# First-layer logit offsets on VectorE, fewer zero products at the head, a stationary-weight third attention for one graph, new orders

## Chip, cores and metric

The kernel runs on all 8 cores of one Trainium2 chip. Each core computes four of the 32 graphs; no core waits for another. The metric is the device time of one launch in microseconds, set by the slowest core.

## The reference

A graph has 256 nodes with 128 features and a dense 0/1 adjacency. Four layers follow each other; each adds its input and normalises over the features:

```
x = layernorm(x + L0(x, adj))   # 8-head attention: logit = q_i + k_j, leaky_relu 0.01, masked softmax, projection, sigmoid
x = layernorm(x + L1(x, adj))   # adj @ x + (1 + eps) x, 128 -> 256 relu -> 128
x = layernorm(x + L2(x, adj))   # adj @ x + eps x, 128 -> 512, rmsnorm, silu -> 128
x = layernorm(x + L3(x, adj))   # 4-head attention: logit = e_i + e_j, leaky_relu 0.2, masked softmax, heads of 32
```

All arithmetic that the change touches is float32. A float32 product is two passes on TensorE, so a trace counts two instructions for each.

## The kernel before

**Stages.** The program works through graphs 0 to 3, and inside each through layers that the code calls 0, 1, 2 and 3. The layers of different graphs are interleaved. Before that, weights are folded: fold_qk (L431 to L440) multiplies the per-head feature weights by the query and key vectors, sixteen passes with only two columns each; fold_values (L451 to L458) folds the value weights with the output projection, sixteen passes of 128 columns; fold_bias does so for the bias.

**Attention.** A softmax weight exp(leaky_relu(q_i + k_j)) is made of exponentials of q and k alone. rows (L477 to L487) makes all query and key logits of a graph as rows, three copies of the queries and one of the keys. key_max (L892 to L897, VectorE) takes the largest key of each head. offsets (L489 to L500, TensorE) turns that into a column of shifts next to the rows in the same bank: one small product with signs, and in layer 0 a second with const_signs for the constant part. logits (L899 to L907, VectorE) adds the column to the rows and clamps. ScalarE then takes the exponential (L697), split (GpSimd or VectorE) cuts the float32 row into three bfloat16 parts, spread (L508) copies a head's row over 128 partitions by a product with ones, edges (L725, ScalarE) makes the edge weights Wt, weights (L960, VectorE) applies the mask. attend (L538) holds Wt stationary and streams the values with a column of ones (129 columns). The last layer's attend3 (L613 to L625) holds the values stationary and streams Wt3 (256 columns), which gives the transposed result; ScalarE copies it out (out3_T), turn_out3 turns it with four transposes, and normalise3 (L1050 to L1061, VectorE) divides by the sums.

**Order.** What runs when is written out by hand in ORDER (L52 to L106): one string for each engine with entries graph:step/part. Each engine works through its string; semaphores make it wait for what it needs, in order. The eight banks of PSUM go round in the order of TensorE's string (plan_banks, L259): a step claims its bank when the last holder has been read. A step may be listed for VectorE or for GpSimd (split, limits, residual0, bias1, bias2), since both define it.

**Zero products.** HEAD_FILLERS (L122) products of zeros, 512 bfloat16 columns wide, run on TensorE before anything else (L650). FILLERS (L118) names steps that run some more when they claim their bank (L475). Nothing reads them:

```
FILLERS = """
    0:fold_qk=3 0:rows0=2 2:turn_K3=5"""
HEAD_FILLERS = 9
```

**Loads.** All loads stand on SP's queue from the start: the fold weights in two halves, graph 0's transposed x, the projection weights (fpw), then the rest.

## Time and profile before

| | |
|---|---|
| median of 3 runs | 135.87 us (135.84 to 135.87) |
| time of the profiled execution | 135.84 us |
| its span on the slowest core (3) | 134.1 us |
| spans of the other cores | 131.5 to 133.8 us |
| TensorE busy on core 3 | 122.3 us, 91% |
| VectorE busy | 114.7 us, 86% |
| ScalarE busy | 92.0 us, 69% |
| GpSimd busy | 53.4 us, 40% |

The span runs from a core's first to its last instruction; the time of the execution is 1.74 us longer than the slowest span. Views of the trace show core 3 where no other core is named. PE is TensorE's products, PEld its weight loads, DVE VectorE, ACT ScalarE, POOL GpSimd.
### The profile page before, as it was taken

What the parts mean: (1) busy time and instruction counts of PE and PEld (TensorE: products, weight loads), DVE (VectorE), ACT (ScalarE), POOL (GpSimd) and SP (SyncE); (2) the same over time, 40 slices, a digit from 0 to 9 for tenths busy, and PEclk for the clock granted to TensorE, in tenths of its full rate; (3) what the DMA queues carried; (4) which work ended last, traced back from release to release, by engine and by line L of the source; (5) the groups of instructions that cost most, each with busy time, mean ns of one, the idle gap of its engine ahead of it and who ended that gap; (6) DMA issues with size and microseconds to landing.
All of it is one profiled execution on the core that took longest, in us unless ns stands there. A gap on an engine that the chain in (4) does not pass through costs nothing.

```text
span 134.1 us, 2700 instructions; the slowest of 8 cores (131.5 to 134.1 us)
## 1 busy us (share of the span) xinstructions
PE 122.3 (91%) x787; PEld 91.5 (68%) x787; DVE 114.7 (86%) x387; ACT 92.0 (69%) x223; POOL 53.4 (40%) x95
## 2 busy tenths in 40 slices
PE   6999999999999999999999999999998897888710
PEld 2389564679579975999898978777686754645210
DVE  6736279997999999999999989589789997999991
ACT  4002279999999889969832596765699678999300
POOL 2000408406003892095076276914341634182341
PEclk9995599999999999999999999999999999999985
DMA  4699971000000000000000000000000000001012
GB/s 128 178 287 232 329 234 45 5 0 0 2 0 5 0 0 0 7 0 2 0 5 0 0 0 0 10 0 0 0 0 0 0 5 0 0 0 39 7 39 78
DMA packets 4574, 5.49 MB, mean 41 GB/s; under 512 B 336, under 2 KB 3920, under 8 KB 4560
## 3 DMA queue, kind: packets, MB, share of 16 engines
q1 hardware_dynamic: 4560, 5.32, 13.8%
q8 instruction: 7, 0.11, 0.3%
q14 instruction: 7, 0.06, 0.1%
HBM read 4.79 MB, written 0.52 MB: 40 GB/s over the span
## 4 chain that ended last, share of the span: by engine, by line
PE 79%; DVE 8%; ACT 7%; issue 3%; POOLq 1%; DVEq 0%; POOL 0%; ACTq 0%
PE bank L538 22%; PE bank L525 11%; PE bank L550 6%; PE bank L577 5%; DVE Wt L960 3%; ACT Wt L725 3%; PE bank L486 3%; PE bank L650 3%; PE bank L508 3%; PE bank L622 3%; PE bank L568 3%; PE bank L594 3%; PE bank L456 3%; PE bank L559 3%; PE bank L475 2%
## 5 line engine op out<-in xcount | busy, mean ns | idle before, releaser
L725 ACT ACTIVATE Wt<-bank,minus_E,E 128x256 f32<-128x256 f32 x96 | 46.1, 578 | 0.4 <-PE bank L508 0.2
L960 DVE SCALAR_TENSOR_TENSOR Wt<-Wt,E,limit 128x256 f32<-128x256 f32 x96 | 44.3, 524 | 0.1
L538 PE MATMUL bank<-G,Wt 128*128 128x129 f32 x256 | 31.8, 276 | 0.0
L538 PEld LDWEIGHTS bank<-G,Wt 128*128 128x128 f32 x256 | 30.3, 191 | 1.6 <-issue 1.1
L525 PE MATMUL bank<-Wp,xT 128*128 128x512 f32 x32 | 16.8, 624 | 0.0
L982 DVE SCALAR_TENSOR_TENSOR zsum<-bank,rden,zsum 128x128 f32<-128x128 f32 x56 | 15.5, 343 | 0.3
L1159 POOL TENSOR_TENSOR row_R<-row_R 40x256 f32<-40x256 f32 (+1 forms) x6 | 4.7, 787 | 18.6 <-ACT row_R L697 18.6
L681 ACT COPY G<-bank 128x512 f32<-128x512 f32 x16 | 9.4, 602 | 2.1 <-PE bank L525 2.0
L508 PE MATMUL bank<-row_R,select 72*128 72x256 bf16 x48 | 9.1, 277 | 0.7 <-POOL row_R L1162 0.6
L622 PE MATMUL bank<-Wt,V 128*64 128x256 f32 x64 | 9.2, 390 | 0.2 <-DVE Wt L960 0.2
L1127 POOL TENSOR_TENSOR x_twice<-zsum,x_twice 128x256 f32<-128x256 f32 x3 | 3.1, 1030 | 14.6 <-ACT zsum L742 14.6
L737 ACT ACTIVATE x<-x_twice,shift,rstd_T 128x128 f32<-128x128 f32 x8 | 3.5, 486 | 7.4 <-POOL shift L1150 7.4
L594 PEld LDWEIGHTS bank<-late_sb,silT 128*128 128x128 f32 x64 | 7.5, 191 | 1.2 <-issue 1.2
L594 PE MATMUL bank<-late_sb,silT 128*128 128x128 f32 x64 | 8.0, 278 | 0.3 <-ACT silT L681 0.3
L577 PE MATMUL bank<-late_sb,agg2T 128*128 128x512 f32 x16 | 8.3, 599 | 0.0
L508 PEld LDWEIGHTS bank<-row_R,select 72*128 72x128 bf16 x48 | 4.4, 98 | 4.9 <-issue 4.0
L659 ACT COPY Wp<-bank 128x512 f32<-128x512 f32 x2 | 1.2, 586 | 9.2 <-PE bank L456 9.2
L622 PEld LDWEIGHTS bank<-Wt,V 128*64 128x64 f32 x64 | 5.1, 136 | 3.2 <-DVE Wt L960 1.3
L525 PEld LDWEIGHTS bank<-Wp,xT 128*128 128x128 f32 x32 | 5.5, 199 | 1.8 <-issue 1.4
L1104 POOL TENSOR_TENSOR own<-adjT,own_share 128x256 f32<-128x256 f32 x8 | 5.9, 752 | 1.7 <-PE bank L550 1.7
L906 DVE TENSOR_SCALAR logs<-bank 104x256 f32<-104x256 f32 (+1 forms) x8 | 3.9, 484 | 3.0 <-PE bank L499 2.8
L550 PE MATMUL bank<-own,x 128*128 128x128 f32 x32 | 6.1, 278 | 0.0
(143 smaller groups left out, 239.7 us busy)
## 6 DMA issues: line engine op xcount, KB each, us to landing
adjT<-adjT SPq DMA_DIRECT2D x4, 256.0 KB, 10.0
late_sb<-late SPq DMA_DIRECT2D x1, 833.0 KB, 12.2
rows_sb<-row_pack SPq DMA_DIRECT2D x1, 704.0 KB, 10.4
xT<-xT SPq DMA_DIRECT2D x4, 128.0 KB, 6.9
fpw_sb<-fpw SPq DMA_DIRECT2D x1, 512.0 KB, 7.1
x_in<-x SPq DMA_DIRECT2D x4, 128.0 KB, 11.3
out<-x SPq DMA_DIRECT2D x4, 128.0 KB, 1.8
fold_sb<-fold SPq DMA_DIRECT2D x1, 320.0 KB, 3.4
```

Of the source, the lines that this page charges most:

```text
L508: mm = pe.matmul(out_bank[:, k * N:(k + 1) * N], select[:, h:h + 1].broadcast_to([QROWS, P]), upper_half(row_R[s][g % 2][:, :]), start=Tru ...
L525: pe.matmul(out_bank[:, :], xT[g][:, m * P:(m + 1) * P], Wp[:, 512 * half:512 * half + 512], start=True, stop=True).then_inc(sig.val_done, 1)
L538: mm = pe.matmul(out_bank[:, k:k + GV], Wt[p][:, m, h, n * P:(n + 1) * P], G[p][:, m, h, :], start=m == 0, stop=m == NB - 1)
L550: mm = pe.matmul(out_bank[:, n * P:(n + 1) * P], src[g % 2][:, m, :], block_mn, start=m == 0, stop=m == NB - 1)
L577: pe.matmul(out_bank[:, :], agg2T[g % 2][:, b * P:(b + 1) * P], W21, start=True, stop=False)
L594: mm = pe.matmul(out_bank[:, b * P:(b + 1) * P], silT[g % 2][:, b, j, :], W22[:, j, :], start=j == 0, stop=j == HID2 // P - 1)
L622: mm = pe.matmul(out_bank[k * HALF:(k + 1) * HALF, c * N:(c + 1) * N], V3[g % 2][:, m, h, :], Wt3[g % 2][:, m, h, :], start=m == 0, stop=m ...
L681: nc.scalar.copy(dst, src).then_inc(ready, 1)
L725: nc.scalar.activation(weight_buffer[s][p][:, m, h, :], bank(g, f"spread{s}", c)[:, k * N:(k + 1) * N], ACT.Relu, scale=E[s][p][:, m, h:h ...
L960: nc.vector.scalar_tensor_tensor(out=w, in0=w, scalar=E2[s][p][:, m, h:h + 1], in1=limit[g][:, m, :], op0=ALU.add, op1=ALU.min).then_inc(s ...
L982: nc.vector.scalar_tensor_tensor(out=zsum[p][:, n, :], in0=products[n][:, h - lo, 0:P], scalar=rden[p][:, n, h:h + 1], in1=(x_bias if h == ...
L1104: last = nc.gpsimd.tensor_tensor(own[g % 2][:, :, :], diagonal(g), own_share[:, layer, :].unsqueeze(1).broadcast_to([P, NB, P]), ALU.add)
```

## The change

- The first layer's offsets leave TensorE. offsets0 is a step of four small instructions on one column: the negated maximum for the key rows, the maximum plus the constant for each of the three query parts, into a tile offset0 in SBUF. The step is defined for ScalarE and for VectorE; the order lists it for VectorE, for all four graphs. The last layer's offsets stay on TensorE.
- HEAD_FILLERS goes from 9 to 4; the five zero products at fold_qk and rows0 and the five at graph 2's turn_K3 go; 3, 5 and 3 stand at graph 2's values3, graph 1's attend3 and graph 2's turn_out3.
- For graph 3 attend3 holds Wt3 stationary and streams the values with their column of ones (33 columns), and normalise3 reads its bank; out3_T and turn_out3 of graph 3 are gone. Its edge weights come head by head, not block by block.
- New orders. From VectorE to GpSimd: split0 and limits of graph 1, bias1 of graphs 1 and 2, bias2 of graph 3. From GpSimd to VectorE: limits of graph 2, residual0 of graphs 2 and 3, bias2 of graphs 1 and 2. SP's order is unchanged.

The core of the diff, the orders cut to their beginnings and ends:

```diff
+GV3 = D3 + 1
-DIRECT = ()
+DIRECT = (3,)
     tensor="""
-        0:fold_qk 0:fold_qk3 0:rows0 0:fold_values/1 0:offsets0 0:fold_values/0 0:turn_K0 1:rows0 0:values/2 1:offsets0
-        0:values/1 0:spread0/0 2:rows0 0:spread0/1 0:fold_bias 0:values/0 0:values/3 1:values/0 2:offsets0 1:values/3
...
-        2:spread3/1 2:values3 3:values3 2:spread3/0 3:turn_K3 1:attend3 3:spread3/0 1:turn_out3 2:attend3 3:spread3/1
-        2:turn_out3 3:attend3 3:turn_out3""",
+        0:fold_qk 0:fold_qk3 0:rows0 0:fold_values/1 1:rows0 0:fold_values/0 0:turn_K0 0:values/2 0:fold_bias
+        0:spread0/0 2:rows0 0:values/0 0:spread0/1 0:values/1 0:values/3 1:values/0 1:values/3 3:rows0 0:spread0/2
...
+        0:turn_out3 2:turn_K3 3:rows3 2:values3 3:offsets3 2:spread3/1 2:spread3/0 1:attend3 3:values3 3:spread3/0
+        3:turn_K3 3:spread3/1 1:turn_out3 2:attend3 2:turn_out3 3:attend3""",
     scalar="""
-        0:value_weights/1 0:exponentials0 0:value_weights/0 0:factors0 0:values/2 1:exponentials0 0:values/1 0:edges0/0
...
+        0:value_weights/1 0:exponentials0 0:factors0 1:exponentials0 0:value_weights/0 0:values/2 0:edges0/0 0:edges0/1
+        0:values/0 0:values/1 0:values/3 0:bias_high 1:values/0 1:values/3 0:edges0/2 0:edges0/3 1:factors0
...
+        3:factors3 3:edges3/0 2:out3_T 3:values3 3:edges3/1""",
     vector="""
-        0:qk_weights 0:bias_terms/0 0:kmax0 0:bias_terms/1 0:logits0 0:bias_terms/2 0:qk3_weights 0:limits 1:kmax0
-        1:logits0 0:bias_terms/3 1:split0 2:kmax0 0:bias0 1:limits 0:weights0/0 2:logits0 0:weights0/1 0:weights0/2
...
+        0:qk_weights 0:kmax0 0:offsets0 0:bias_terms/0 0:bias_terms/1 0:bias_terms/2 0:qk3_weights 0:logits0 0:limits
+        0:bias_terms/3 1:kmax0 1:offsets0 1:logits0 2:kmax0 0:bias0 2:offsets0 2:logits0 0:weights0/0 0:weights0/1
+        3:kmax0 3:offsets0 2:limits 0:weights0/2 3:logits0 0:weights0/3 0:head_sum/0 0:head_sum/1 1:weights0/1
...
+        2:weights3/0 0:norm/F 1:normalise3 3:weights3/0 1:moments/F 2:normalise3 3:weights3/1 2:residual3 1:norm/F
+        2:moments/F 3:normalise3 3:residual3 3:moments/F 2:norm/F 3:norm/F""",
     gpsimd="""
-        0:split0 0:x_terms 2:limits 1:x_terms 0:bias_rest 2:split0 0:residual0 0:own_terms 0:rsqrt/T 3:split0 2:x_terms
...
+        0:split0 1:split0 1:limits 0:x_terms 1:x_terms 0:bias_rest 0:own_terms 2:split0 0:residual0 3:split0 0:rsqrt/T
+        3:limits 2:x_terms 0:bias1 1:rsqrt/T 1:own_terms 3:x_terms 1:bias1 0:rsqrt/C 2:rsqrt/T 1:rsqrt/C 2:own_terms
...
-    0:fold_qk=3 0:rows0=2 2:turn_K3=5"""
+    2:values3=3 1:attend3=5 2:turn_out3=3"""
-HEAD_FILLERS = 9
+HEAD_FILLERS = 4
...
-    claims = [step for step in program("tensor") if not step[1].startswith("offsets")]
+    claims = [step for step in program("tensor") if step[1] != "offsets3"]
...
-        signs, const_signs = sb("signs", [KROW + H0, KROW + H0]), sb("const_signs", [KROW + H0, KROW + H0])
+        offset0 = two("offset0", [KROW + H0, 1])
+        signs = sb("signs", [KROW + H3, KROW + H3])
...
-                def offsets(g, s):
-
-                    keys, h = slice(KROW, KROW + heads[s]), heads[s]
-                    column = bank(g, f"rows{s}")[:, N:N + 1]
+                def offsets3(g):
+
+                    keys = slice(KROW, KROW + H3)
                     pe.wait_ge(sig.own_share_ready, 1)
-                    pe.wait_ge(sig.kmax_done[s], g + 1)
-                    mm = pe.matmul(column[0:KROW + h, :], signs[keys, 0:KROW + h], kmax[s][g % 2][keys, :],
-                                   start=True, stop=s == 3)
-                    if s == 0:
-                        pe.wait_ge(sig.qk_ready, 1)
-                        mm = pe.matmul(column[0:KROW + h, :], const_signs[keys, :], qk_const[keys, :], start=False, stop=True)
-                    mm.then_inc(sig.offset_done[s], 1)
+                    pe.wait_ge(sig.kmax_done[3], g + 1)
+                    pe.matmul(bank(g, "rows3")[0:KROW + H3, N:N + 1], signs[keys, :], kmax[3][g % 2][keys, :],
+                              start=True, stop=True).then_inc(sig.offset_done[3], 1)
...
+                    if g in DIRECT:
+                        for h in range(H3):
+                            pe.wait_ge(sig.weight_ready[3], part_count("vector", "weights", 3, g, h))
+                            for n in range(NB):
+                                k = (n * H3 + h) * GV3
+                                for m in range(NB):
+                                    mm = pe.matmul(out_bank[:, k:k + GV3], Wt3[g % 2][:, m, h, n * P:(n + 1) * P],
+                                                   V3[g % 2][:, m, h, 0:GV3], start=m == 0, stop=m == NB - 1)
+                        mm.then_inc(sig.direct_done, 1)
+                        return
...
-                        dve.wait_ge(sig.offset_done[s], g - 1)
+                        dve.wait_ge(sig.logits_ready[s], g - 1)
...
+                def offsets0(g):
+
+                    p, keys = g % 2, slice(KROW, KROW + H0)
+                    dve.wait_ge(sig.kmax_done[0], g + 1)
+                    dve.wait_ge(sig.qk_ready, 1)
+                    if g >= 1:
+                        dve.wait_ge(sig.offset_done[0], g)
+                    nc.vector.tensor_scalar(offset0[p][keys, 0:1], kmax[0][p][keys, 0:1], -1.0, None, ALU.mult)
+                    for part in range(PARTS):
+                        last = nc.vector.tensor_scalar(offset0[p][part * QUAD:part * QUAD + H0, 0:1], kmax[0][p][keys, 0:1],
+                                                       qk_const[keys, 0:1], None, ALU.add)
+                    last.then_inc(sig.offset_done[0], 1)
...
-                    nc.vector.tensor_scalar(logs[s][p][:, :], src[0:KROW + heads[s], 0:N], src[0:KROW + heads[s], N:N + 1],
+                    nc.vector.tensor_scalar(logs[s][p][:, :], src[0:KROW + heads[s], 0:N],
+                                            offset0[p][:, 0:1] if s == 0 else src[0:KROW + heads[s], N:N + 1],
...
-                    products = bank(g, "turn_out3")[:, :].rearrange("p (k e) -> p k e", e=HALF)
+                    if g in DIRECT:
+                        products = bank(g, "attend3")[:, 0:NB * H3 * GV3].rearrange("p (k e) -> p k e", e=GV3)
+                    else:
+                        products = bank(g, "turn_out3")[:, :].rearrange("p (k e) -> p k e", e=HALF)
                     den = rden3[p][:, :, :].rearrange("p b h -> p (b h)")
-                    dve.wait_ge(sig.out3_done, g + 1)
+                    if g in DIRECT:
+                        dve.wait_ge(sig.direct_done, 1)
+                    else:
+                        dve.wait_ge(sig.out3_done, g + 1)
```

ScalarE's offsets0 is the same four instructions as activations; no order calls it. At start-up VectorE clears the two offset0 tiles in place of const_signs and no longer fills const_signs.

## Rows read from the trace of the kernel before

**Rows 1.** Cores, two of eight: span, mean granted TensorE clock.

```profile
core 1: 131.5 us, clock 0.971
...
core 3: 134.1 us, clock 0.957
```

**Rows 2.** Stretches of core 3: length; busy PE, PEld, DVE, ACT, POOL; clock; DMA.

```profile
9.20:17.00 7.80, 7.80 (x28) 5.78 (x28) 3.45 (x12) 1.92 (x6) 1.47 (x2) 0.56 1.00 287
...
30.00:45.00 15.00, 15.00 (x111) 12.49 (x111) 13.96 (x50) 14.76 (x35) 4.86 (x6) 1.00 0.01 2
...
97.50:112.00 14.50, 12.54 (x93) 9.61 (x91) 13.80 (x38) 12.01 (x29) 5.32 (x9) 1.00 0.01 1
```

**Rows 3.** A stretch of core 1, same columns.

```profile
9.20:14.50 5.30, 5.27 (x28) 4.02 (x27) 3.45 (x12) 1.92 (x6) 1.47 (x2) 0.82 0.91 238
```

**Rows 4.** Chain of waits, core 3, head: start, length, what.

```profile
1.18 4.02 PE bank L650 x9
...
6.61 1.88 PE bank L439 x16
...
8.71 0.45 PE bank L475 x2
...
9.19 0.68 PE bank L486 x2
...
11.42 0.43 PE bank L495 x2
11.85 0.35 PE bank L499 x2
...
17.11 0.27 PE bank L495 x2
17.37 0.18 PE bank L499 x2
```

**Rows 5.** Timeline of TensorE, core 1, head: start, length, operation, count.

```profile
8.23 1.13 PE L486 MATMUL bank<-xT,Wqk 128*104 128x256 f32 x2
9.39 1.95 PE L456 MATMUL bank<-fpw_sb,fold_sb 128*128 128x128 f32 x8
```

**Rows 6.** Timeline of ScalarE, core 1, head.

```profile
12.36 0.42 ACT L697 ACTIVATE row_R<-logs 72x256 f32<-72x256 f32 x1 [0.39 <-DVE logs L906]
12.92 0.59 ACT L659 COPY Wp<-bank 128x512 f32<-128x512 f32 x1
...
16.59 3.76 ACT L725 ACTIVATE Wt<-bank,minus_E,E 128x256 f32<-128x256 f32 x8
```

**Rows 7.** Timeline of ScalarE, core 3: the same step as the last.

```profile
19.13 3.77 ACT L725 ACTIVATE Wt<-bank,minus_E,E 128x256 f32<-128x256 f32 x8
```

**Rows 8.** Timeline of VectorE, core 1, head, with idle time before.

```profile
4.35 0.68 DVE L830 COPY ablk<-fold_sb 32x2 f32<-32x2 f32 x4 [1.24 <-DMA fold_sb<-fold]
...
9.35 0.48 DVE L878 TENSOR_SCALAR bias_terms<-fpw_sb,fold_sb 128x128 f32<-128x128 f32 x2 [1.23 <-DMA fpw_sb<-fpw]
9.87 0.43 DVE L897 TENSOR_REDUCE kmax<-bank 8x1 f32<-8x256 f32 x1
...
12.24 0.60 DVE L881 SCALAR_TENSOR_TENSOR bias_terms<-fpw_sb,fold_sb,bias_terms 128x128 f32<-128x128 f32 x2
12.76 0.16 DVE L852 COPY Wqk<-bank 128x12 f32<-128x12 f32 x1
...
15.06 0.49 DVE L906 TENSOR_SCALAR logs<-bank 104x256 f32<-104x256 f32 x1 [0.88 <-PE bank L499]
```

**Rows 9.** Chain of waits, core 3, end.

```profile
103.20 0.44 DVE x2b L951
...
124.86 1.85 PE bank L622 x8
...
128.13 0.22 DVE rden L1057
```

**Rows 10.** Timeline of VectorE, core 3, end.

```profile
127.86 0.30 DVE L1000 BATCH_NORM_AGGREGATE mv_F<-stats_F 128x2 f32<-128x6 f32 x2
```

More of the change, by code:

```diff
@@ L196, in __init__ @@
         self.out3_done, self.sum3_done, self.out3_read = new("out3_done"), new("sum3_done"), new("out3_read")
+        self.direct_done = new("direct_done")
         self.out_stored = each("out_stored", 2)
@@ L222, in bank_read @@
             "aggregate2": self.agg2_ready, "project2": self.y["D"],
[L223 removed]
+            "turn_x3": self.x3T_ready, "values3": self.V3_ready,
+            "attend3": self.out3_read if g in DIRECT else self.out3T_ready,
             "turn_out3": self.out3_read}[name], g + 1)]
@@ L638, in _ @@
                     rows0=lambda g: rows(g, 0), rows3=lambda g: rows(g, 3),
-                    offsets0=lambda g: offsets(g, 0), offsets3=lambda g: offsets(g, 3),
+                    offsets3=offsets3,
                     spread0=lambda g, c: spread(g, 0, c), spread3=lambda g, c: spread(g, 3, c),
@@ L688, in values @@
                              bank(g, "values", c)[:, :].rearrange("p (h e) -> p h e", e=P), sig.val_ready)
+                def offsets0(g):
+                    p, keys = g % 2, slice(KROW, KROW + H0)
+                    act.wait_ge(sig.kmax_done[0], g + 1)
+                    act.wait_ge(sig.qk_ready, 1)
+                    if g >= 1:
+                        act.wait_ge(sig.offset_done[0], g)
+                    nc.scalar.mul(offset0[p][keys, 0:1], kmax[0][p][keys, 0:1], -1.0)
+                    for part in range(PARTS):
+                        last = nc.scalar.activation(offset0[p][part * QUAD:part * QUAD + H0, 0:1], kmax[0][p][keys, 0:1],
+                                                    ACT.Identity, bias=qk_const[keys, 0:1])
+                    last.then_inc(sig.offset_done[0], 1)
                 def exponentials(g, s):
@@ L811, in clear @@
                     nc.vector.memset(ones[:, :], 1.0)
-                    for t in (Wqk, Wqk3, ablk, signs, const_signs):
+                    for t in (Wqk, Wqk3, ablk, *offset0, signs):
                         last = nc.vector.memset(t[:], 0.0)
@@ L895, in key_max, with offsets0 @@
                     if g >= 2:
-                        dve.wait_ge(sig.offset_done[s], g - 1)
+                        dve.wait_ge(sig.logits_ready[s], g - 1)
                     nc.vector.reduce_max(kmax[s][p][keys, 0:1], src[keys, 0:N], AX.X).then_inc(sig.kmax_done[s], 1)
+                def offsets0(g):
+                    p, keys = g % 2, slice(KROW, KROW + H0)
+                    dve.wait_ge(sig.kmax_done[0], g + 1)
+                    dve.wait_ge(sig.qk_ready, 1)
+                    if g >= 1:
+                        dve.wait_ge(sig.offset_done[0], g)
+                    nc.vector.tensor_scalar(offset0[p][keys, 0:1], kmax[0][p][keys, 0:1], -1.0, None, ALU.mult)
+                    for part in range(PARTS):
+                        last = nc.vector.tensor_scalar(offset0[p][part * QUAD:part * QUAD + H0, 0:1], kmax[0][p][keys, 0:1],
+                                                       qk_const[keys, 0:1], None, ALU.add)
+                    last.then_inc(sig.offset_done[0], 1)
                 def logits(g, s):
@@ L1063, in _ @@
                 steps = dict(
+                    offsets0=offsets0,
                     kmax0=lambda g: key_max(g, 0), kmax3=lambda g: key_max(g, 3),
```

77 lines of the change are left out of this document (34 added, 43 removed).

## The prediction

> **What bounds the kernel now.** First the cores: the slowest ends at 134.1 us, another at 131.5, with a lower mean clock on the slow one [rows 1]. Then the stretches of the slow core. From 9.2 to 17 TensorE is busy all the time at a mean granted clock of 0.56; the other core, over its own stretch of the same 28 instructions, has 0.82 [rows 2, 3]. So the slow core does its weight folding almost wholly at 1.2 GHz, the other only part of it. From 30 to 45 TensorE has no gap, but ScalarE is busy 14.76 of 15 us and VectorE 13.96; from 97.5 VectorE is busy 13.80 of 14.5 and TensorE is not full [rows 2]. Three engines bound it in turn, with little slack.
>
> One number ties head and end: the first edge weights of graph 0 on ScalarE begin at 16.59 on the fast core and 19.13 on the slow one, 2.54 apart; the spans are 2.6 apart [rows 1, 6, 7]. What comes after the first edges takes the same 115 us on both. So I price the head by the time of the first edges, the rest by what is added or taken behind them.
>
> In the head's chain nine zero products take 4.02 us (0.45 each) and two later ones 0.45 (0.22 each): by these lengths the first run at 1.2 GHz and the later at 2.4. Then sixteen fold products take 1.88 us at 2.4 GHz; but they begin at 6.6, behind the zero products, while small copies from the same load began at 4.35 on a core where it landed late [rows 4, 8].
>
> **The change, part by part.**
>
> *Zero products at the head.* Eight of nine-plus-three, and two before the rows product, go: 12 to 4 ahead of the fold. TensorE then waits for the load, some 4.4 on a late core [rows 8]. With so little work before it I take the fold products at 1.2 GHz: twice 1.88, so 3.8, to 8.3 with the two small products; weights on VectorE as now, 0.70 from 8.49 to 9.19, to 9.0; the rows product at 1.2 GHz 1.13 [rows 4, 5], to 10.1. The slow core had 9.87, the fast 9.36: nothing won here, up to 0.7 lost. The loss is partly covered: the value fold can't start before the projection weights land, which VectorE's first bias term awaited until 9.35 [rows 8].
> The Trainium skill, TensorE: Matmul & The Clock Gate, section "What's actually happening", says that the default state is the throttled one and that activity releases it. By that rule the fold stays at half clock without the zero products, which speaks against the edit; the zero products' lengths agree with it. With the fold at the full clock the sum would be 1.9 less in this step.
>
> *What the clock does next.* Now fold products of two columns lie between the zero products and the real work, and the clock falls behind them; on the slow core a mean of 0.56 over 7.8 us means some 6.9 at 1.2 GHz [rows 2]. After the change rows, fold, rows, fold stand in one row with no offset pair between them: at 1.2 GHz 1.13 + 1.95 + 1.13 + 1.95 = 6.2 us without a gap from 9.0 [rows 5]. I take it that this unbroken work brings 2.4 GHz back by 15 on every core.
>
> *Offsets on VectorE.* Gone from TensorE: a pair of products per graph, 0.43 + 0.35 for the first on the slow core, 0.27 + 0.18 for each later one [rows 4], 2.1 us in all, with a round trip in which VectorE idled 0.88 before a logits step [rows 8]. The wait that key_max has now is on VectorE's own logits: nothing, in-order queue. Added, despite the change's name, on VectorE alone (the order lists no such step for ScalarE): four tiny instructions per graph. No such row exists; nearest are four copies of 32x2 to different partitions, 0.68. Below, if they overlap wholly, one copy's 0.17; above, 0.8 with a semaphore at each end. I take 0.68, 2.7 over four graphs, ends 0.7 and 3.2. At start-up two small memsets replace one, and three copies go: VectorE waits there for the fold anyway; uncovered, under 0.3.
>
> VectorE's queue up to the second graph's logits is then: maximum 0.43, offsets 0.68, three pairs of bias terms 0.48 + 0.60 + 0.60, two copies 0.3, logits 0.49, limits (taken as logits) 0.4, a pair 0.60, maximum 0.43, offsets 0.68, logits 0.49: 6.2. Neighbours overlap by 0.08 (12.24 + 0.60 against 12.76) [rows 8], so 5.5: from 10.1 to 15.6. ScalarE's new order puts the second graph's exponential, then the second half of the value weights, then one copy ahead of the first edges: 0.42 + 0.59 + 0.59, less overlap 1.4 [rows 6]: **first edges at 17.0**, against 19.13: **-2.1**. TensorE is level with that: from 9.0 the 6.2 us, to 15.2, then at 2.4 GHz one values product, twice as wide as a rows product (0.68), and the first spread, to about 17. But one values copy that was ahead of the first edges is now behind them, on a ScalarE that is full: **+0.5**.
>
> *Behind the first edges.* Offset pairs of graphs 2 and 3 leave TensorE, 2 x 0.45; ScalarE's full stretch hides half: **-0.4** (ends 0 and -0.9). VectorE gives a split, two first-layer bias sums and the last graph's second one to GpSimd and takes two residuals and two bias sums: five steps of about 0.4 us given, four taken, and a limits step swapped for another. GpSimd is busy 4.86 of 15 [rows 2]; its split of graph 1 takes longer than VectorE's, but the spreads that wait for it stand on TensorE behind graph 0's first attention, and the x terms queued behind it wait for the bias sum anyway: 0, ends -0.4 and +0.4. One stood on the end's chain, the 0.44 us x2b sum [rows 9]: **-0.4**. The offsets' remaining 1.4 on VectorE lie in stretches with 1.0 idle per 15 [rows 2], with the split's 0.8 gone: 0, end +1.
>
> *Last graph.* Sixteen 256-column products, a copy and four transposes go; 32 products of 33 columns with Wt3 stationary come. Nearest is the fold product, two columns and 128x128 weights: 1.88/16 = 0.12; 32 make 3.8, eight of them (0.9) behind the last weights. Now the last products end at 126.71, and a copy and transposes take until 128.13. But VectorE was itself busy until 128.16 [rows 9, 10]. Its work is only reordered (graph 2's normalising ahead of the last weights), so: 0, ends -0.5 and +0.5. *Zero products in the tail* (3, 5, 3 for 5, 0.22 each): at most 1.1 before the second graph's attention; TensorE isn't full there: 0, end +0.4. Moved loads: none; SP's queue is the same.
>
> Sum: 134.1 - 2.1 + 0.5 - 0.4 - 0.4 = 131.7. The profiled execution took 135.84, 1.74 more than its span, and the median is 135.87: **133.4**. About 0.2% (0.27 us) is what a measurement can tell.
>
> **The rivals.**
> *VectorE takes over.* If its net addition (2.7 + 4 x 0.42 - 5 x 0.42 = 2.3 us) isn't covered, 133.4 + 2.3 = 135.7; half covered, 134.5. For: 13.96 of 15 busy. Against: its 1.0 idle per stretch, and the round trips that vanish.
> *The lower clock stays, slower.* TensorE now waits in the head, for VectorE's logits and GpSimd's split; if the clock stays at 1.2 GHz beyond 16.5, each us costs 0.5. The gain of 2.4 is used up at 21.3; twice the slow core's low stretch, from 10, ends at 24: 133.4 + 0.5 x 7.5 = 137.2. Against: the unbroken 6.2 us. (The rule of the Trainium skill's page above, that activity releases the clock, would work this way.)
> *The lower clock in the tail.* The narrow products fill TensorE less; at 1.2 GHz 32 take 7.5, the last eight 1.9, so +1 to +3.5: 134.4 to 136.9. Against: the added zero products.
> *Nothing moves:* the slow core's low stretch recurs and only offsets and x2b count: 135.84 - 0.8 = 135.0; with VectorE's load, 135.8.
>
> **How the numbers follow.** Forecast 0.60 (132.2 to 134.4: offsets' ends -1, second pair -0.5, others). VectorE 0.14, recurring stretch 0.10, lower clock in the head 0.09, in the tail 0.07. Faster: 0.60 + 0.08 (VectorE) + 0.07 (recurring) + 0.05 (tail) = 0.80; same: 0.03 + 0.03 = 0.06; slower: 0.09 + 0.03 + 0.02 = 0.14. Two in ten left out gives 132.2 to 135.6.
>
> **What would show it.** Fold products near 4 us long from about 4.4; no core with a granted clock of 0.50 past 15; first edges near 17.0; VectorE's four offset steps within 0.7 of the maximum; last normalising straight behind other VectorE work. It is wrong if the first edges come after 18.5, if the clock is low past 17 on some core, if it falls before the last products, or if TensorE gets gaps while VectorE has none.

## The result and the profile after

The changed kernel takes 134.91 us (median of 6 runs, 134.54 to 135.24) against 135.87: a ratio of 0.9927 (95% interval 0.9904 to 0.9949), 0.96 us faster. The forecast was 133.4, 2.47 us faster: the direction held, the size did not. 134.91 also lies outside the forecast's own 132.2 to 134.4. The profiled execution took 134.54, 1.79 over its longest span. It was one of the quicker ones, 0.37 below the median, so its spans show 0.37 less of the miss than the median has.

The cores of the changed kernel: span, mean granted clock. Core 3, the slow one of the profiled execution before, has gained 2.2 us; core 1, a good one there [rows 1], has lost 0.6. Which cores are slow changes from one execution of the kernel before to the next: in another, core 1 took 134.2.

```profile
core 1: 132.1 us, clock 0.983
core 2: 132.7 us, clock 0.973
core 3: 131.9 us, clock 0.972
```

The first two stretches of core 3, columns as in [rows 2]:

```profile
9.20:17.00 7.80, 6.77 (x32) 5.10 (x32) 7.10 (x28) 3.06 (x9) 2.39 (x4) 1.00 0.95 264
30.00:45.00 15.00, 15.00 (x104) 11.76 (x103) 14.89 (x51) 14.54 (x36) 6.90 (x12) 1.00 0.01 2
```

VectorE is busy 7.10 us of the head's 7.80 instead of 3.45, and 14.89 of 15 in the middle instead of 13.96. The clock column needs care: the record of the granted clock begins with its first rise, at 10.8 to 13.0 us by core, and what lies before counts as 1.00. That the head ran at 1.2 GHz until then shows in the lengths of the products. TensorE's timeline on the slowest core, 2 (start, length, operation, count, idle time before):

```profile
4.25 1.87 PE L441 MATMUL bank<-fold_sb 128*128 128x2 f32 x8
6.34 1.86 PE L441 MATMUL bank<-fold_sb 128*128 128x2 f32 x8 [0.21 <-DMA fold_sb<-fold]
...
8.91 1.18 PE L488 MATMUL bank<-xT,Wqk 128*104 128x256 f32 x2 [0.28 <-DVE qk_const L888]
9.89 1.92 PE L458 MATMUL bank<-fpw_sb,fold_sb 128*128 128x128 f32 x8
11.60 1.06 PE L488 MATMUL bank<-xT,Wqk 128*104 128x256 f32 x2
12.45 1.34 PE L458 MATMUL bank<-fpw_sb,fold_sb 128*128 128x128 f32 x8
```

The sixteen fold products take 3.73 us where they took 1.88 [rows 4], but they begin 2.4 us earlier; the rows product comes at 8.91. The second fold is cut short (1.34 against 1.92): there the clock rises (at 13.0), and it stays up until the tail.

VectorE and ScalarE on the same core, to be set beside [rows 6 to 8]:

```profile
10.13 0.43 DVE L917 TENSOR_REDUCE kmax<-bank 8x1 f32<-8x256 f32 x1 [1.27 <-PE bank L488]
10.60 0.15 DVE L926 TENSOR_SCALAR offset<-kmax 8x1 f32<-8x1 f32 x1
10.76 0.66 DVE L928 TENSOR_SCALAR offset<-kmax,qk_const 8x1 f32<-8x1 f32 x3
...
15.88 0.48 DVE L939 TENSOR_SCALAR logs<-bank,offset 104x256 f32<-104x256 f32 x1
```

```profile
16.72 0.56 ACT L666 COPY Wp<-bank 128x512 f32<-128x512 f32 x1
17.19 0.58 ACT L688 COPY G<-bank 128x512 f32<-128x512 f32 x1
17.67 3.74 ACT L745 ACTIVATE Wt<-bank,minus_E,E 128x256 f32<-128x256 f32 x8
```

The offsets hold VectorE 0.85 us a graph (10.60 to 11.45), and its queue from the maximum to the second logits' end takes 6.2. The first edges come at 17.67 (16.63 to 17.67 by core), 1.46 before those of the slow core [rows 7] and 1.1 behind those of the good one [rows 6].

To see where the rest went, cut each core's time into four parts: up to VectorE's first maximum, on to TensorE's first aggregate (the product with the adjacency in graph 0's second layer), on to the end of VectorE's last weights, and on to the end. The slowest core before has 9.91 + 39.33 + 76.76 + 8.06 = 134.06. The slowest core after has 10.13, 36.36, 78.62 and 7.63, together 132.75. So 2.97 is won before the aggregate, 1.86 lost behind it, 0.43 won at the end and 0.22 lost at the start. On a good core of before (1) the four are 9.87, 36.83, 76.75 and 8.06: there only 0.5 is won before the aggregate. The middle part in both kernels, as a stretch of core 3 before and of core 2 after:

```profile
49.20:126.00 76.80, 72.95 (x518) 57.24 (x516) 70.92 (x226) 58.01 (x146) 36.31 (x64) 1.00 0.01 3
```

```profile
46.50:125.10 78.60, 74.95 (x529) 59.74 (x533) 73.72 (x232) 57.96 (x147) 36.00 (x63) 1.00 0.01 3
```

VectorE has 2.8 us more of busy time for six instructions more. Some of it is the same step taking longer. On core 2 of the changed kernel, VectorE and then GpSimd:

```profile
68.73 2.13 DVE L994 SCALAR_TENSOR_TENSOR Wt<-Wt,E,limit 128x256 f32<-128x256 f32 x4
70.79 1.02 DVE L1046 TENSOR_SCALAR x<-y_C,mv_C,rstd_C 128x128 f32<-128x128 f32 x2
...
74.75 1.17 DVE L1069 SCALAR_TENSOR_TENSOR tanh<-tanh,gate 128x512 f32<-128x512 f32 x1
```

```profile
69.74 1.71 POOL L1145 TENSOR_TENSOR own<-adjT,own_share 128x256 f32<-128x256 f32 x2
...
74.64 1.86 POOL L1145 TENSOR_TENSOR own<-adjT,own_share 128x256 f32<-128x256 f32 x2 [1.44 <-PE bank L547]
```

The silu step takes 0.68 elsewhere, here 1.17, beside GpSimd's own terms. I call a VectorE step stretched if it is over 0.15 us longer than the median of its line and tiles. Before, there were 8 or 9 such steps on a core, after 13 on most (10 on core 0). In the middle part alone, what they take beyond the median adds up to 2.5 us before and 3.7 after: 1.2 of the 2.8.

The cut at the aggregate is TensorE's, and TensorE can be ahead while VectorE is not. So cut also at a step of VectorE's own, graph 0's first mean and variance (mv_T): core 1 before, core 3 before and core 2 after.

```profile
42.49 0.30 DVE L1000 BATCH_NORM_AGGREGATE mv_T<-stats_T 128x2 f32<-128x6 f32 x2
```

```profile
45.03 0.30 DVE L1000 BATCH_NORM_AGGREGATE mv_T<-stats_T 128x2 f32<-128x6 f32 x2
```

```profile
42.87 0.30 DVE L1034 BATCH_NORM_AGGREGATE mv_T<-stats_T 128x2 f32<-128x6 f32 x2
```

Counted from the first maximum they come at 32.6, 35.1 and 32.7: against the slow core 2.4 is won by then, against the good one nothing. From there to the end of the last weights every core of before takes 80.96 to 80.99, most cores after 82.2 (core 0: 81.7). By VectorE's own steps the order behind the head thus loses 1.25; the rest of the 1.86 is a lead of TensorE that VectorE never had.

TensorE's last products on core 4:

```profile
121.53 1.87 PE L620 MATMUL bank<-V,Wt 128*128 128x33 f32 x16
123.59 3.04 PE L620 MATMUL bank<-V,Wt 128*128 128x33 f32 x16 [0.19 <-DVE Wt L994]
```

Sixteen narrow products take 1.87 us, the next sixteen 3.04: in the trace's record the clock of core 4 falls to 0.50 at 124.3, amid them. It falls before the last products end on four of the eight cores (2, 3, 4, 5); these take 7.63 to 8.22 from the last weights to the end, the other four 7.23 to 7.44.

### The profile page after: what moved, and what is told of

Same layout as the page of the kernel before. It is cut to its first block, busy times and chain, and to the rows that moved or that the text cites. A ratio compares the mean times of both kernels' runs of the same rounds, so it can differ in the third digit from the quotient of the medians.

```text
span 132.7 us, 2688 instructions; the slowest of 8 cores (131.1 to 132.7 us)
## 1 busy us (share of the span) xinstructions
PE 119.4 (90%) x773; PEld 93.0 (70%) x779; DVE 118.1 (89%) x400; ACT 90.4 (68%) x222; POOL 54.1 (41%) x96
## 4 chain that ended last, share of the span: by engine, by line
DVE 38%; PE 22%; ACT 14%; issue 9%; POOL 9%; DMA 4%; POOLq 1%; ACTq 1%; SPq 0%; another core or an unknown queue 0%; DVEq 0%
DVE Wt L994 13%; DVE zsum L1016 8%; ACT Wt L745 7%; DMA fold_sb<-fold 4%; PE bank L629 3%; PE bank L591 3%; DVE tanh L1069 2%; PE bank L547 2%; PE bank L488 2%; PE bank L620 2%; ACT G L688 2%; DVE gate L1062 2%; PE bank L441 1%; DVE logs L939 1%; POOL rstd_T L1186 1%
## 5 line engine op out<-in xcount | busy, mean ns | idle before, releaser
L994 DVE SCALAR_TENSOR_TENSOR Wt<-Wt,E,limit 128x256 f32<-128x256 f32 x96 | 43.4, 514 | 0.0
L522 PE MATMUL bank<-Wp,xT 128*128 128x512 f32 x32 | 15.9, 599 | 0.8 <-ACT Wp L666 0.8
L1181 POOL TENSOR_SCALAR ve_T<-mv_T 128x2 f32<-128x2 f32 x4 | 1.3, 320 | 15.9 <-DVE mv_T L1034 15.9
L1145 POOL TENSOR_TENSOR own<-adjT,own_share 128x256 f32<-128x256 f32 x8 | 6.4, 822 | 1.5 <-PE bank L547 1.4
L1069 DVE SCALAR_TENSOR_TENSOR tanh<-tanh,gate 128x512 f32<-128x512 f32 x8 | 5.9, 747 | 0.8 <-ACT tanh L787 0.8
L629 PE MATMUL bank<-Wt,V 128*64 128x256 f32 x48 | 6.5, 388 | 0.0
L787 ACT ACTIVATE tanh<-gate,half_rms 128x512 f32<-128x512 f32 x8 | 5.7, 720 | 0.6 <-POOL half_rms L1234 0.6
```

The source lines that it names most:

```text
L522: pe.matmul(out_bank[:, :], xT[g][:, m * P:(m + 1) * P], Wp[:, 512 * half:512 * half + 512], start=True, stop=True).then_inc(sig.val_done, 1)
L629: mm = pe.matmul(out_bank[k * HALF:(k + 1) * HALF, c * N:(c + 1) * N], V3[g % 2][:, m, h, :], Wt3[g % 2][:, m, h, :], start=m == 0, stop=m ...
L994: nc.vector.scalar_tensor_tensor(out=w, in0=w, scalar=E2[s][p][:, m, h:h + 1], in1=limit[g][:, m, :], op0=ALU.add, op1=ALU.min).then_inc(s ...
L1069: nc.vector.scalar_tensor_tensor(out=t, in0=t, scalar=1.0, in1=gate[g % 2][:, b, :], op0=ALU.add, op1=ALU.mult).then_inc(sig.sil_done[b], 1)
```

## The experiments

Each ran beside the kernel before, which then stood at 135.88 to 136.0; the ratio is to that. "First edges" are graph 0's first edge weights on ScalarE. "Parts" are the three lengths from above (first maximum to aggregate, aggregate to last weights, last weights to end), "stretched" the number of such steps; both are medians over the eight cores of one profiled execution.

| kernel | us | ratio (95%) | first edges, by core | parts | stretched |
|---|---|---|---|---|---|
| before | 135.87 | | 16.5 to 19.1 | 37.25, 76.76, 8.06 | 8 |
| changed | 134.91 | 0.9927 (0.9904 to 0.9949) | 16.6 to 17.7 | 36.36, 78.61, 7.53 | 13 |
| old_fewer_zero_products | 136.32 | 1.0039 (1.0015 to 1.0064) | 17.3 to 19.3 | 39.17, 76.76, 8.06 | 8 |
| new_old_zero_products | 134.91 | 0.9915 (0.9891 to 0.9939) | 16.8 to 17.4 | 36.31, 78.64, 7.58 | 13 |
| old_offsets_on_vector | 135.31 | 0.9962 (0.9944 to 0.9979) | 15.0 to 16.8 | 37.89, 76.72, 8.02 | 8 |
| new_order_offsets_on_tensor | 138.81 | 1.0204 (1.0179 to 1.0229) | 16.3 to 20.0 | 40.65, 77.77, 8.06 | 10 |
| new_last_graph_turned | 134.81 | 0.9919 (0.9896 to 0.9941) | 16.9 to 17.6 | 36.37, 78.56, 8.01 | 13 |
| new_zero_products_between_heads | 134.10 | 0.9872 (0.9859 to 0.9885) | 16.8 to 17.7 | 36.35, 78.59, 7.30 | 13 |
| new_no_late_offsets | 134.38 | 0.9887 (0.9869 to 0.9906) | 16.7 to 17.5 | 36.33, 78.61, 7.25 | 15 |
| new_short_head_queue | 134.44 | 0.9881 (0.9864 to 0.9899) | 15.4 to 16.5 | 36.83, 77.74, 7.26 | 10 |
| new_sums_on_gpsimd | 135.34 | 0.9968 (0.9955 to 0.9981) | 16.8 to 18.0 | 36.36, 79.34, 7.26 | 15 |
| new_head_old_middle | 133.95 | 0.9846 (0.9818 to 0.9874) | 16.8 to 17.8 | 36.46, 77.59, 8.03 | 7 |
| new_head_old_middle_narrow_end | 134.01 | 0.9852 (0.9823 to 0.9880) | 16.6 to 17.8 | 36.45, 78.16, 7.34 | 7 |
| new_no_late_own_terms | 133.29 | 0.9809 (0.9780 to 0.9839) | 16.9 to 17.5 | 36.35, 77.50, 7.26 | 10 |
| new_gpsimd_aside | 133.68 | 0.9835 (0.9812 to 0.9859) | 16.7 to 17.5 | 36.35, 77.53, 7.76 | 10 |
| new_gpsimd_aside_zero_products | 133.14 | 0.9784 (0.9758 to 0.9810) | 16.7 to 17.8 | 36.35, 77.53, 7.46 | 11 |

### What ends the lower clock in the head

**old_fewer_zero_products**

```
-    0:fold_qk=3 0:rows0=2 2:turn_K3=5"""
+    2:turn_K3=5"""
-HEAD_FILLERS = 9
+HEAD_FILLERS = 4
```

> The kernel before with only the zero products at the head cut (nine to four, the 3 before the fold and the 2 before the first rows product gone); offsets on TensorE, old order, last graph as before. Theory H (the zero products at the head shift the lower clock's stretch): fold products near 3.8 us long from about 4.4, no core with a granted clock of 0.50 past 15, first edges of graph 0 by 18.3 on every core, time 134.2 to 135.2 (ratio 0.988 to 0.995). Theory O (it is the offset pairs between the folds that keep the clock low, so only their removal ends the stretch): some core keeps 0.50 past 16, first edges after 18.5 there, time 135.6 to 136.5 (ratio 0.998 to 1.005).

Theory O: slower by 0.4 us. In the profiled execution seven of eight cores now have their first edges past 18 (before, two), and the clock rises at 12.0 to 17.3. Taken by itself, this part of the change does not end the low stretch; it puts more cores into it.

**new_old_zero_products**

```
-    2:values3=3 1:attend3=5 2:turn_out3=3"""
+    0:fold_qk=3 0:rows0=2 2:values3=3 1:attend3=5 2:turn_out3=3"""
-HEAD_FILLERS = 4
+HEAD_FILLERS = 9
```

> The changed kernel with the old zero products at the head (nine, then 3 before the fold and 2 before the first rows product). Theory H: the lower clock again lasts past 15 on some core, first edges of graph 0 after 18.5 there, time 135.8 to 137 (1.0 to 2.0 above the changed kernel's 134.9). Theory O: with no offset pair between rows and folds the clock is back by 15 even so, fold products 1.88 us for sixteen, first edges 16.5 to 17.7 on every core, time 134.4 to 135.1.

134.91, the changed kernel's own time: theory O. Theory H falls with these two. With the offsets off TensorE the zero products count nothing that these runs can tell (ratios 0.9915 and 0.9927).

**old_offsets_on_vector**: each graph's offsets0 goes from TensorE's order to VectorE's, behind kmax0; all else as before.

> The kernel before with only the offsets of the first layer moved from TensorE to VectorE, straight behind each maximum (old order, old zero products, old last graph). Theory V (VectorE is the bound, so its 4 x 0.85 us of offset steps are paid nearly in full): first edges 0.3 to 0.8 later than before on a core whose clock is back early, time 136.5 to 138. Theory O (removal of the pairs from TensorE ends the lower clock early): no core with 0.50 past 15.5, time 134.3 to 135.4. Both together: 135.4 to 136.3.

The time lies in theory O's range, but V has its share. No core keeps the lower clock past 13.7 in the head, and the first edges come at 15.0 to 16.8 instead of 16.5 to 19.1. But first edges to aggregate is 31.1 to 31.8 where it was 30.1: TensorE has idle time there (1.4 to 2.2 us; none before), and on four cores a second stretch at 0.50 (from about 23 to 27).

**new_order_offsets_on_tensor**: the changed kernel's order, with each graph's pair of offset products on TensorE again; last graph turned as before.

> The changed kernel's order with the offsets back on TensorE (each pair behind the product that follows its rows product; graph 2's and 3's behind values/0 and spread0/3), last graph turned as before. To be set against the changed kernel with the last graph turned (134.81), which differs in the offsets alone. Theory O (the offset pairs keep the clock low): 0.50 past 15 on most cores, first edges after 18, time 135.8 to 137. Theory N (the new order ends the low stretch by itself): no core with 0.50 past 15, time 134.5 to 135.2.

It differs from new_last_graph_turned (134.81) in the offsets alone, and is 4.0 us slower: theory O, and past its range. TensorE's timeline on this kernel's core 1:

```profile
9.18 1.18 PE L484 MATMUL bank<-xT,Wqk 128*104 128x256 f32 x2 [0.28 <-DVE qk_const L866]
10.15 1.92 PE L454 MATMUL bank<-fpw_sb,fold_sb 128*128 128x128 f32 x8
12.00 0.50 PE L493 MATMUL bank<-kmax,signs 8*104 8x1 f32 x2
12.37 0.48 PE L497 MATMUL bank<-qk_const,const_signs 8*104 8x1 f32 x2
12.78 1.18 PE L484 MATMUL bank<-xT,Wqk 128*104 128x256 f32 x2
13.75 1.92 PE L454 MATMUL bank<-fpw_sb,fold_sb 128*128 128x128 f32 x8
...
16.60 2.08 PE L523 MATMUL bank<-Wp,xT 128*128 128x512 f32 x2
```

and the same place without the pairs, on core 4 of new_last_graph_turned:

```profile
9.79 1.92 PE L458 MATMUL bank<-fpw_sb,fold_sb 128*128 128x128 f32 x8
11.49 1.06 PE L488 MATMUL bank<-xT,Wqk 128*104 128x256 f32 x2
12.35 1.82 PE L458 MATMUL bank<-fpw_sb,fold_sb 128*128 128x128 f32 x8
...
14.31 1.13 PE L522 MATMUL bank<-Wp,xT 128*128 128x512 f32 x2
```

In neither is there a gap in these lines. With the pairs the values product still takes 2.08 at 16.60, and the record has the rise at 20.9; without them it takes 1.13 at 14.31, and the rise is at 13.9. With the pairs three cores escape (first edges 16.3 to 17.8), five don't. Two of the three have the clock back by 11.8 and end at 132.9 and 133.1; the five end at 135.8 to 137.0. So most of the 4.0 is the clock, not the pairs' own time.

### What the last graph's products do

**new_last_graph_turned**

```
-DIRECT = (3,)
+DIRECT = ()
```

with 3:out3_T and 3:turn_out3 back at the ends of their orders.

> The changed kernel with the last graph's third layer as before (out3 copied and transposed after wide products); all else as changed. Theory T (the narrow products let the lower clock in before the end): TensorE's granted clock falls only after the last products, end 0.3 to 0.8 earlier on the slowest core, time 134.1 to 134.6. Theory V (VectorE sets the end anyway, the form of the products counts nothing): 134.7 to 135.1. If the narrow products save what they take away (a copy and four transposes, 1.4 us on TensorE and ScalarE): 135.5 to 136.3.

134.81, V's number. The clock falls behind the last products on every core, as T has it, but with the copy and the transposes it is 8.01 from the last weights to the end. Without the clock's fall the narrow products would save something; the next run measures it.

**new_zero_products_between_heads**

```
 for h in range(H3):
+    for _ in range(2 if h else 0):
+        pe.matmul(out_bank[:, 2 * H3 * GV3:], zeros[:, 0:P],
+                  zeros[:, 2 * H3 * GV3:], start=True, stop=True)
     pe.wait_ge(sig.weight_ready[3], ...)
```

> The changed kernel with two zero products of 248 columns ahead of each of the last graph's heads 1, 2 and 3 (about 0.22 us each time at 2.4 GHz). Theory T (the run of narrow products lets the lower clock in, and that costs the end): granted clock high until the last products on every core, last weights to last products 1.2 to 1.5 on every core (now 1.23 to 2.30), time 134.2 to 134.7. Theory V (VectorE sets the end): 134.8 to 135.1. If the narrow products are late without the lower clock, too: 135.0 to 135.4.

134.10, below theory T's range: 0.8 faster than the changed kernel, for work added, and 0.7 faster than the turned form. TensorE on core 4, the core shown above:

```profile
122.05 0.98 PE L622 MATMUL bank<-V,Wt 128*128 128x33 f32 x8
122.86 0.38 PE L617 MATMUL bank<-zeros 128*128 128x248 bf16 x2
...
125.23 0.98 PE L622 MATMUL bank<-V,Wt 128*128 128x33 f32 x8
```

Each head's eight products take 0.98 or a little more (the third 1.07), the clock stays up on every core until the products are done, and last weights to end is 7.52 at most (8.22 in the changed kernel). The zero products did not hold the clock everywhere, as new_head_old_middle_narrow_end below shows.

### What is lost behind the aggregate

**new_no_late_offsets**: 2:offsets0 and 3:offsets0 left out of VectorE's order.

> The changed kernel without the offset steps of graphs 2 and 3 on VectorE (2 x 0.85 us left out; their logits take the offsets of graphs 0 and 1, so the output is another). Theory V (VectorE's added work eats what TensorE gives): second graph's edges to aggregate shorter by 1 to 1.7, time 133.2 to 134.0 (0.9 to 1.7 below the changed kernel). Theory H2 (behind the head the offsets are hidden by the new order; what is missing is lost elsewhere): 134.6 to 135.0.

134.38 lies between the two ranges, 0.5 below the changed kernel. No part but the last moved, and that one by the clock, which fell early on two cores instead of four in this execution. So theory V's gain did not come where V looked for it; the 0.5 is not traced to the steps left out. VectorE and GpSimd on core 2 show why so little even of VectorE's own time was won:

```profile
22.89 0.43 DVE L917 TENSOR_REDUCE kmax<-bank 8x1 f32<-8x256 f32 x1
23.35 1.25 DVE L958 TENSOR_SCALAR limit<-adjT 128x512 bf16<-128x512 f32 x1
```

```profile
23.15 1.17 POOL L1207 TENSOR_TENSOR Wt<-rows_sb,bias_rows 128x512 f32<-128x512 f32 x1 [1.76 <-ACT bias_rows L671]
```

The limits step, 0.43 in the changed kernel, has slipped under GpSimd's bias rest, where the tiny offset steps had stood unstretched. A weights step at 18.05 is stretched, too (0.82). At the first head sum VectorE is 0.30 ahead of the changed kernel on this core (28.39 against 28.69), and it had begun 0.28 ahead. Of 1.70 us taken away nothing is left. And from the first edges to the aggregate TensorE has no idle time in either kernel.

**new_short_head_queue**: VectorE's and ScalarE's heads in the old order, fold_bias two spreads later.

> The changed kernel with VectorE's and ScalarE's head in the old order (one pair of bias terms ahead of the maximum, one ahead of the first logits, the last ones behind the second logits; second half of the value weights ahead of the second exponential; fold_bias two spreads later on TensorE). Theory Q (the first edges wait for VectorE's queue up to the second logits, and the end follows the first edges): first edges 0.8 to 1.4 earlier (15.4 to 16.8 by core), time 133.7 to 134.3. Theory V (VectorE's sum of work is the bound whatever the first edges do): first edges earlier all the same, time 134.7 to 135.1.

134.44 lies between the two ranges. The first edges came 1.4 earlier (median 15.73), the aggregate 1.0 later (47.05). Part of that is the clock: on cores 2 to 5 of this execution the record stands at 0.81 from 21 to 25 or 36. But on the other four, at 1.00 throughout, the aggregate is 0.6 later all the same, so the first edges no longer measure what follows. What is won comes behind: the middle part is 0.9 shorter with 10 stretched steps, 0.5 of it by VectorE's own cut (81.73 from mv_T to the last weights, against 82.22).

**new_sums_on_gpsimd**: 2:residual0, 3:residual0, 1:bias2 and 2:bias2 from VectorE's order into GpSimd's.

> The changed kernel with four steps given back from VectorE to GpSimd as in the kernel before (first-layer residuals of graphs 2 and 3, second bias sums of graphs 1 and 2): 4 x 0.42 us less on VectorE, more on GpSimd. Theory V (VectorE's sum of work is the bound): 133.4 to 134.3. Theory P (VectorE's steps are stretched where GpSimd runs beside them, 0.48 to 0.95; work given to GpSimd comes back as stretch): stretched steps on VectorE up from 13 to 15 or more, time 134.6 to 135.4.

Theory P by time and count: with 1.7 us less for VectorE the middle part is 0.7 longer, with 15 stretched steps. But stretch is not all of it. Stretched steps give back 1.0 of the 1.7, and VectorE's busy time there falls by no more than 0.2. The 0.7 itself is idle time: 0.9 more of waits for GpSimd, 0.7 of it in one piece for a residual (x_twice). The old share of VectorE and GpSimd in the new order is no cure.

**new_head_old_middle** and **new_head_old_middle_narrow_end**: the changed kernel's orders up to the cut at the aggregate, the orders of before (without the first layer's offsets) behind it; the second with the narrow products, zero products between them, and 2:normalise3 ahead of 3:weights3/1.

> The changed kernel up to graph 0's first aggregate (about 46 us), and from there on every engine's order, the shares of VectorE and GpSimd, the last graph and the tail's zero products as in the kernel before. Theory M (the change gains up to the aggregate, 36.35 from the first maximum against 36.8 to 39.3, and loses behind it: aggregate to last weights 78.6 against 76.75, because VectorE's steps are stretched 13 times instead of 8 and it has more of them): first maximum to aggregate 36.3 to 36.5, aggregate to last weights 76.6 to 77.0, time 132.9 to 133.6. Theory B (the new order is balanced as a whole; the early gain comes from work put off): aggregate to last weights 78 or more, time 134.5 to 135.2.

> As the last one, but with the last graph's narrow products, two zero products of 248 columns ahead of its heads 1, 2 and 3, three ahead of graph 2's turn, and graph 2's normalising ahead of the last weights. Theory T with M (the narrow products help once the clock is held): 132.5 to 133.2, 0.2 to 0.6 below the last one. Theory V (VectorE sets the end in either form): the same as the last one within 0.2. Theory B: 134.0 to 134.5.

The first is 0.96 faster than the changed kernel, by the 1.0 that its middle part is shorter; of 1.85 lost there, 1.0 is thus the new order and shares behind the aggregate. The other 0.83 stayed, against theory M's number. By VectorE's own cut at mv_T less stayed: 81.30, against 80.98 before and 82.22 in the changed kernel. The second is the same within 0.1. VectorE then has graph 2's normalising to do ahead of the last weights (+0.57) instead of behind them (-0.69). And the clock fell here on two cores, in spite of the zero products between the heads: on core 4 at 124.8, on core 7 at 124.3, amid the last eight products, which took 1.42 and 1.73 there and 0.98 elsewhere. Why it held on all cores of new_zero_products_between_heads and new_gpsimd_aside_zero_products, and not here, is not shown.

**new_no_late_own_terms**: 2:own_terms and 3:own_terms left out of GpSimd's order.

> The changed kernel without the own terms of graphs 2 and 3 on GpSimd (left out; their aggregates take those of graphs 0 and 1, so the output is another). Theory P (GpSimd's steps stretch VectorE's beside them): the three stretched steps of VectorE between 69 and 76 us are back at 0.48, 0.35 and 0.69, aggregate to last weights 77.3 to 77.8 against 78.6, time 133.6 to 134.3. If the stretch is VectorE's own: 134.7 to 135.0.

**new_gpsimd_aside**: all the work kept, GpSimd's steps moved.

```
-    ... 0:x_terms 1:x_terms 0:bias_rest 0:own_terms 2:split0 ...
+    ... 0:x_terms 0:bias_rest 1:x_terms 2:split0 0:own_terms ...
-    ... 0:rsqrt/C 2:rsqrt/T 1:rsqrt/C 2:own_terms 0:rms 2:bias1 3:own_terms ...
+    ... 0:rsqrt/C 2:own_terms 2:rsqrt/T 1:rsqrt/C 0:rms 2:bias1 3:own_terms ...
-    if g >= 2:
-        pool.wait_ge(sig.agg2_done, g - 1)
+    if g in (0, 2):
+        pool.wait_ge(sig.rden_ready, count("vector", "head_sum", g, 2))
```

(and own1, own2 with a buffer for each graph).

> The changed kernel with the same work on every engine, but four GpSimd steps moved to where VectorE adds head sums out of PSUM: own terms of graph 0 behind graph 0's last head sum has begun, of graph 2 behind graph 2's, of graph 3 behind graph 2's first bias sum (four own-term buffers instead of two), and x terms of graph 1 behind the bias rest. Theory P (VectorE's steps are stretched only beside GpSimd's, and that is what lengthens the stretch behind the aggregate): stretched steps 13 to about 8, aggregate to last weights 77.3 to 77.8 (78.6 in the changed kernel), time 133.5 to 134.2. If the stretch only moves to other VectorE steps: 78.4 or more, time 134.6 to 135.1. First maximum to aggregate stays 36.35 if TensorE bounds that part (it has no idle time there), 35.8 if VectorE does.

> As the last one, with the two zero products ahead of heads 1, 2 and 3 of the last graph. If the two causes add up: 0.5 to 0.8 below the last one, 132.8 to 133.5; last weights to end 7.3 to 7.5 on every core. If one hides the other: the same as the last one within 0.2.

The first two shortened the middle part by the same 1.1, one by leaving GpSimd's steps out (133.29, below the range that it was given), one by moving them (133.68). The second keeps every operation. It also removes a wait: with a buffer for each graph GpSimd's own terms need not wait for TensorE (1.44 on core 2 above). But VectorE's idle time in the middle part is the same with and without the move (4.9 us), and its busy time falls by 1.1, so it is the lengths and not the waits: the stretch is shown as a cause and not only as a companion. By VectorE's own cut at mv_T the loss of 1.25 shrinks to 0.15 (81.13 against 80.98). Stretched steps went to 10 or 11, not to about 8; the weights steps that the own terms still overlap at their end are among them. First maximum to aggregate stayed at 36.35, with no idle time of TensorE from the first edges on: TensorE bounds that part. The last run adds the zero products and takes off another 0.54, at the lower end of what was expected: the two causes add up. The clock stayed up until the last products on all its cores; in new_gpsimd_aside it fell before on four. VectorE and GpSimd on core 4 of that kernel, where the steps of core 2 were shown above:

```profile
69.19 1.66 DVE L996 SCALAR_TENSOR_TENSOR Wt<-Wt,E,limit 128x256 f32<-128x256 f32 x4
70.77 0.60 DVE L1048 TENSOR_SCALAR x<-y_C,mv_C,rstd_C 128x128 f32<-128x128 f32 x2
...
74.31 0.68 DVE L1071 SCALAR_TENSOR_TENSOR tanh<-tanh,gate 128x512 f32<-128x512 f32 x1
```

```profile
72.90 1.42 POOL L1147 TENSOR_TENSOR own<-adjT,own_share 128x256 f32<-128x256 f32 x2
```

This kernel, 133.14 us, keeps all the work and is 1.8 us faster than the changed one and 2.9 faster than the one before, which then stood at 136.0.

## Why the prediction was right and wrong

**The zero products at the head: right.** The fold products took twice their former length, from 4.25 on; the rows product came at 8.91 against 9.0; nothing was won, and new_old_zero_products, with the same time, bears that out. The Trainium skill, TensorE: Matmul & The Clock Gate, section "What's actually happening", which calls the throttled state the default, had stood against this edit. The fold's 3.73 us agrees with it. What that costs is covered by the earlier start.

**What the clock does next: right, and more than it says.** In the head no core was at 1.2 GHz past 13.0. I put that down to unbroken work with no offset pair in it. The pair of runs with and without the pairs shows the pairs to be the reason, worth up to 4.0 us in the new order, though TensorE had no gap with them either. Fewer zero products without that would have cost time (136.32).

**First edges at 17.0: 0.67 too early.** This term came out smaller than priced. The offsets took 0.85 a graph, not 0.68 (the upper end was 0.8), and the whole queue 6.2, the sum without the overlaps that I took off. So it was -1.46 in place of -2.1.

**Behind the first edges: the step that failed.** I summed +0.5 (a values copy), -0.4 (second offset pairs), -0.4 (x2b) and 0 for the steps exchanged between VectorE and GpSimd; the new order itself had no term. Up to the aggregate the part was better than that: from the first edges 30.1 became 28.8. Then the middle part came out 1.86 longer. The exchange that I priced at 0, ends -0.4 and +0.4, counted only the steps' own lengths. It left out that a step on one engine lengthens a step on the other, and that a new order decides which steps stand beside each other: the own terms that stretch VectorE's steps at 69 to 76 us were GpSimd's in both kernels. Moving four GpSimd steps aside took 1.1 off. Most of the other 0.7 is no loss of VectorE's but TensorE's early aggregate: by VectorE's own cut at mv_T the loss was 1.25, and 0.15 of it is left after the move. In that cut, by the lengths of VectorE's steps, stretch adds 1.4 us, the exchanged sums 0.4 and graph 2's normalising 0.85, half of which the end part saves again. Steps overlap a little, so VectorE is busy 2.3 us more, and it waits 1.0 less.

**The last graph at 0, ends -0.5 and +0.5: 0 was measured, but by luck, as a sum of two.** The clock fell before the last products, one of the signs of being wrong that I had named; this rival took place on four cores. Its price there was 0.3 to 0.9 in the last part, under its +1 to +3.5. Without it the narrow products are worth 0.7 against the turned form (134.10 and 134.81). The zero products in the tail, priced at 0 with an end of +0.4, were not changed by themselves in any run, so their share is not shown.

**The rivals.** "VectorE takes over" gives the measured size, 134.5 half covered to 135.7, by another way: not by its added steps (leaving 1.7 us of them out moved neither of the first two parts) but mainly by the stretch that the new order brings. "Nothing moves" gave 135.0, close to the measured time, but the low stretch of the slow core [rows 2] did not recur on any core of the profiled execution.

In numbers, on the slowest core: the forecast's span of 131.7 became 132.75. First edges +0.64; edges to aggregate -1.29 against +0.5 - 0.4, so -1.4; the middle part +1.86 against -0.4, so +2.3; last weights to end -0.43 against 0. That is +1.1, the 1.05 that the spans differ by within the rounding. With the profiled execution 0.37 below the median, the miss of 1.5 us is accounted for.

## What to carry to other kernels

Price a step that moves between VectorE and GpSimd, and any new order, by what will stand beside each step on the other engine; here GpSimd's steps did least harm under VectorE's reads of PSUM. Tiny products between large ones on TensorE, and runs of narrow ones, cost more here than their own time, by the clock (138.81 against 134.81 us, 134.91 against 134.10). Compare lengths of the same product along the timeline, since a busy engine and a mean clock near 1 both hide it (0.987 on the core that took 137.0 us). Where three engines are each full in turn, a milestone such as the first edges stops being a measure of the end as soon as the order around it changes. Cut the span at several points instead, and at points of the engine that will set the end: a lead of TensorE at its aggregate was no lead of VectorE.

## What the runs showed of the hardware

**VectorE and GpSimd hold each other up, and mostly the one that begins first keeps its time.** The pair of steps shown above for core 2, silu and own terms, on core 0 of the changed kernel, VectorE and GpSimd:

```profile
73.84 0.68 DVE L1069 SCALAR_TENSOR_TENSOR tanh<-tanh,gate 128x512 f32<-128x512 f32 x1
```

```profile
73.87 1.92 POOL L1145 TENSOR_TENSOR own<-adjT,own_share 128x256 f32<-128x256 f32 x2 [1.57 <-PE bank L547]
```

On core 0 VectorE begins 0.03 ahead and takes its 0.68, and the first of GpSimd's two own terms takes 1.23 instead of 0.73. On core 2 VectorE begins 0.11 behind and takes 1.17. Core 0, with ten stretched steps, has a middle part of 77.85; the other seven, with 13 or 14, have 78.59 to 78.62. The head sums, which read PSUM, keep their 0.34 beside own terms that run from 55.76 to 57.17 on core 2. The Trainium skill, SBUF — State Buffer, section "Who interferes with whom", says that a VectorE instruction with two SBUF inputs contends with a GpSimd instruction that reads SBUF, and that issue order decides who blocks. The silu steps on the two cores agree with that, and the weights steps agree with the first half (0.48 alone, 0.95 beside). The recorded starts do not always tell who blocks: on core 2 a weights step at 117.13 took 0.90 though GpSimd's step began 0.01 behind it, at 117.14. I had not weighed this rule for the exchanged steps or for the new order.

**A clock that falls under a busy engine.** On core 4 TensorE had no gap over 0.2 us from 120.5 on, and its clock fell at 124.3, amid the narrow products; with six short zero products of 248 columns among them it held until the products were done, on all cores of two runs and on six of eight of a third. On core 1 of new_order_offsets_on_tensor TensorE had no gap from 9.18 on, and by the lengths of its products it stayed at 1.2 GHz until 20.9, where the record has the rise.
